# Gated attention and expert kernel: fewer first spins, W2's copies and the 12 sum earlier in their queues, and a last store in two parts

## What was changed

ScalarE copies W2's first two chunks of every batch ahead of the ReLU of the 21 part, in place of behind it (batch 0 already did). After a batch's last pair VectorE does the 12 sum ahead of the low copy of the 21 part. The spin has 19 turns in place of 36. The last 128 rows of the last tile are added and stored in two halves of 256 columns.

```diff
@@ ScalarE, expert(b)
                     h_hi_11(g)
-                    if g == 0:
+                    if p == 0:
                         w2_hi_of(b, 0)
                         w2_hi_of(b, 1)
                     h_hi(g, "21")
...
-                    if p == 0 and b:
-                        w2_hi_of(b, 0)
-                        w2_hi_of(b, 1)
@@ ScalarE, end
-            for j in range(TT):
-                act.wait_ge(res_ready, TT * (NT - 1) + j + 1)
-                act.dma_start(out[(NT - 1) * TB + j * P:(NT - 1) * TB + (j + 1) * P, :], x1f[:, j, :]
+            parts = [(j, 0, D) for j in range(TT - 1)] + [(TT - 1, 0, D // 2), (TT - 1, D // 2, D)]
+            for n, (j, c0, c1) in enumerate(parts):
+                act.wait_ge(res_ready, TT * (NT - 1) + n + 1)
+                act.dma_start(out[(NT - 1) * TB + j * P:(NT - 1) * TB + (j + 1) * P, c0:c1], x1f[:, j, c0:c1]
                               ).then_inc(out_stored, 16)
-            act.wait_ge(out_stored, 16 * (NT - 1) + 16 * TT)
+            act.wait_ge(out_stored, 16 * (NT - 1) + 16 * len(parts))
@@ VectorE, add_result(b, u)
-                    dve.scalar_tensor_tensor(x1f[:, j, :], bank[:, PROD_BANK[j] if u else j, :], gate_t4, x1f[:, j, :],
-                                             ALU.mult, ALU.add).then_inc(res_ready, 1)
+                    whole = j < TT - 1 or n < NT - 1
+                    for cols in (slice(0, D),) if whole else (slice(0, D // 2), slice(D // 2, D)):
+                        dve.scalar_tensor_tensor(x1f[:, j, cols], bank[:, PROD_BANK[j] if u else j, cols], gate_t4,
+                                                 x1f[:, j, cols], ALU.mult, ALU.add).then_inc(res_ready, 1)
@@ VectorE, expert(b), behind the pairs
                 g = NP * (b + 1) - 1
+                sum_h(g, "12")
                 h_lo(g, "21")
-                sum_h(g, "12")
                 h_lo(g, "12")
@@ TensorE, spin()
-                for _ in range(36):
+                for _ in range(19):
                     pe.transpose(bank[:, 0, 0:P], ident[:, :], ident[:, :])
```

## What the kernel has to compute

```python
q = x_q @ W_q
kv = x_kv @ W_kv
attn = softmax((q k^T + position_bias) / SCALE); y = attn v; return y @ W_proj
...
top1 = argmax(mean(x, axis=1) @ Wr + br)
h = relu(x @ W1[top1] + b1[top1])
out = h @ W2[top1] + b2[top1]
...
x = x + tanh(g_xattn[0]) * xattn(layernorm(x), ctx_1024, ...)
x = x + tanh(g_ffn[0]) * ffn(layernorm(x), ...)
```

## The kernel as it stood

| | us |
|---|---|
| timed, median of 3 | 2009.02 (2008.24 to 2009.05) |
| profiled execution | 2008.51 |
| its span | 2006.5 |
| TensorE busy | 1995.6 (99%) |
| VectorE busy | 1567.5 (78%) |
| ScalarE busy | 1292.0 (64%) |
| granted TensorE clock | 1.00 |
| last matmul starts | 2002.63 |
| VectorE adds the last tile's four results | 2001.09 to 2003.82 |
| ScalarE's queue issues its four stores | 2001.87 to 2004.18 |

### Profiler output for the unedited kernel

How to read it: one execution, slowest core, us unless ns; L and a number is a source line. 1 busy time by engine, 2 the same in 40 slices (tenths; PEclk the granted TensorE clock), 3 DMA queues, 4 the chain that set the end, 5 groups by cost and what they waited for, 6 DMA issues and landing times.

```text
span 2006.5 us, 37498 instructions
## 1 busy us (share of the span) xinstructions
PE 1995.6 (99%) x13956; PEld 1595.9 (80%) x13956; DVE 1567.5 (78%) x2524; ACT 1292.0 (64%) x2327; POOL 993.4 (50%) x995
## 2 busy tenths in 40 slices
PE   9999999999999999999999999999999999999999
PEld 8888877777777777777777777888888888888887
DVE  6454559999999999999999996677766766767773
ACT  3323259999999999999999996664434443433441
POOL 1121227777777777778777786552311312311220
PEclk9999999999999999999999999999999999999999
DMA  8666578545556656555655544883253253234223
GB/s 300 224 211 219 196 249 223 167 123 162 166 155 178 179 130 164 148 167 162 189 153 133 158 133 117 270 295 112 64 195 104 66 177 100 84 126 153 95 63 116
DMA packets 150884, 322.31 MB, mean 161 GB/s; under 512 B 15538, under 2 KB 48306, under 8 KB 149170
## 3 DMA queue, kind: packets, MB, share of 16 engines
q1 hardware_dynamic: 119378, 262.25, 44.6%
q10 hardware_dynamic: 31328, 57.68, 7.8%
HBM read 246.47 MB, written 73.40 MB: 159 GB/s over the span
## 4 chain that ended last, share of the span: by engine, by line
PE 96%; ACT 1%; DVE 1%; issue 1%; DMA 1%; SPq 0%; ACTq 0%; DVEq 0%; POOL 0%; POOLq 0%
PE bank L1535 23%; PE bank L1726 17%; PE bank L1702 14%; PE bank L1420 13%; PE bank L1436 12%; PE bank L1553 12%; PE bank L1619 3%; PE bank L1478 1%; PE bank L1638 1%; DMA y<-y_scr 1%; PE bank L1453 1%; DVE h_sum L1322 0%; PE bank L1444 0%; ACT xs L690 0%; SPq L411 0%
## 5 line engine op out<-in xcount | busy, mean ns | idle before, releaser
L1083 DVE CUSTOM_DVE_ANT_0 xs<-bank,bias_sb 128x1024 f32<-128x1024 f32 x512 | 609.6, 1220 | 30.6 <-PE bank L1436 30.2
L690 ACT ACTIVATE xs<-xs,exp_bias 128x1024 f32<-128x1024 f32 x512 | 582.3, 1143 | 11.4 <-DVE exp_bias L1083 9.1
L571 POOL TENSOR_SCALAR xs<-xs,inv_sum 128x1024 f32<-128x1024 f32 x512 | 569.7, 1127 | 25.2
L1535 PEld LDWEIGHTS bank<-ident,xs 128*128 128x128 f32 x4096 | 467.7, 140 | 101.1 <-issue 44.3
L1535 PE MATMUL bank<-ident,xs 128*128 128x128 f32 x4096 | 536.3, 274 | 3.3 <-ACT probsT L654 1.7
L1145 DVE COPY probsT<-bank 128x512 f32<-128x512 f32 x512 | 334.4, 684 | 20.4 <-PE bank L1535 20.4
L1436 PE MATMUL bank<-pack 128*128 128x512 f32 x1024 | 347.5, 430 | 0.1
L654 ACT ACTIVATE probsT<-bank 128x512 f32<-128x512 f32 x512 | 289.9, 594 | 75.2 <-PE bank L1535 66.7
L567 POOL TENSOR_TENSOR inv_sum<-row_sum,minus_one 128x2 f32<-128x2 f32 x256 | 178.9, 699 | 218.3 <-ACT xs L690 218.3
L1553 PE MATMUL bank<-probsT,v_sb 128*32 128x256 f32 x4096 | 247.3, 382 | 0.0
L605 POOL TENSOR_TENSOR w_sum<-w_raw,w_sum 128x256 f32<-128x256 f32 x32 | 38.7, 1209 | 321.6 <-DVE wb_lo L1239 320.3
(11 more groups left out here) (152 smaller groups left out, 3116.4 us busy)
## 6 DMA issues: line engine op xcount, KB each, us to landing
bias_sb<-bias SPq DMA_DIRECT2D x128, 512.0 KB, 5.7
pack<-q_scr SPq DMA_DIRECT2D x128, 256.0 KB, 5.8
pack<-k_scr SPq DMA_DIRECT2D x128, 256.0 KB, 6.4
w_raw<-W SPq DMA_DIRECT2D x128, 256.0 KB, 2.8
k_scr<-qk_out ACTq DMA_DIRECT2D x32, 512.0 KB, 3.7
q_scr<-qk_out ACTq DMA_DIRECT2D x32, 512.0 KB, 7.7
w_raw<-W1c SPq DMA_DIRECT2D x32, 512.0 KB, 3.6
xin<-x SPq DMA_DIRECT2D x8, 1024.0 KB, 7.5
```

What stands on the lines that cost most here:

```text
L571: pool.tensor_scalar(xs[:, k, :], xs[:, k, :], inv_sum[:, k:k + 1], 0.0, ALU.mult, ALU.add).then_inc(normalised, 1)
L690: act.activation(xs[:, i, :], xs[:, i, :], ACT.Exp, bias=exp_bias[:, i:i + 1], scale=-1.0, accum_out=row_sum[:, i:i + 1]).then_inc(exp_rea ...
L1083: dve.tensor_tensor_reduce(out=xs[:, j % NX, :], in0=scores_bank(j), in1=bias_sb[:, qt, :], scale=-INV_SCALE, scalar=3.4e38, op0=ALU.add, ...
L1535: last = pe.transpose(bank[:, pT_bank(h3, j, half), k * P:(k + 1) * P], xs[:, j % NX, kt * P:(kt + 1) * P], ident[:, :])
```

## Expected

The prediction took TensorE to bound the kernel, so each part was worth only the TensorE idling removed: 0.3 + 2.0 + 0.8 + 0.1 = 3.2 us off 2009.0, giving 2005.8 us, range 2003.6 to 2007.8.

## On the chip

About level: a run takes 0.21% less time than it did.

The changed kernel takes 2004.23 us (median, 2003.6 to 2006.02), the kernel before 2008.68 us in the same comparison: ratio 0.9979, 95% interval 0.9972 to 0.9986. That is 4.45 us by the medians, 0.21% faster. All comparisons leave out one execution of the kernel before that took 5176.61 us.

What follows compares the result with a forecast made beforehand.

Steps and rivals of the forecast that it cites:

- the bound: Whole kernel: time changes by no more than 0.2% either way, given a chance of 0.71.
- the full value of the spin: Kernel start: all of the 3 us from fewer turns is kept, total about 2003.2 us; no separate chance given.
- First pairs: Start of batches 1 to 3: W2's copies ahead of the 21 part remove TensorE's 0.68 us gap, 2.0 us in all.
- Last pairs: End of the experts' batches: two TensorE waits of 0.4 us for h_sum go, 0.8 us gained.
- Spin: Kernel start: 19 turns end about 3 us sooner, but VectorE holds the first value product and queries; 0.3 us kept.
- Last store: Kernel end: second half leaves no sooner, pays one more issue, for half the bytes; 0.1 us gained, a guess.
- The risk named for the slower side: Before the first value product: idling drops the clock, next 24 matmuls take 10.9 instead of 5.45 us, total 2011.3; slower 0.03.

## Looking back

### Why the prediction came out as it did

The main cause of the 4.45 us is that TensorE no longer waits for a PSUM bank at the ends and the beginnings of the experts' batches. With the order behind the last pair put back alone the kernel took 2006.48 us and its expert stretch 2.24 us more; with W2's copies put back alone it took 2006.64 us and the stretch 2.15 us more. (The first is the low copy of the 21 part ahead of the 12 sum on VectorE, the second W2's first two copies behind the ReLU of the 21 part on ScalarE.) The two orders together account for 4.22 of the 4.4 us by which the span became shorter: from the experts' second row in the chain to the start of the last matmul (the expert stretch) the profile has 648.62 us before and 644.40 us after.

Point by point:

- The prediction said 2005.8 us, in a range of 2003.6 to 2007.8, and gave 0.71 to a change within 0.2%. The measured 2004.23 us lies in the range and on the forecast side. The move, 0.21%, is just beyond the bound that it thought likeliest to hold, but its interval (0.14 to 0.28%) covers both sides. (The forecast called 2003.2, the time with the full value of the spin, the low end; its range starts at 2003.6.) That the time is in the range is in part luck: the low side was there for a spin worth its full 3 us, which did not come, and the last pairs, which brought the surplus, had no allowance.
- First pairs: forecast 3 x 0.68 = 2.0 us, measured 2.07 in the two traces and 2.15 with W2's copies put back. This term was right because it was read from the starts of the matmuls: 66 of them took 15.65 us where 14.97 were needed, and 14.97 after the change. (At 5.45 for 24 they are 14.99, a slip without weight.) The mechanism was right too. In batch 1 VectorE's 12 sum began at 1522.36 before, behind W2's low copies that had waited 1.22 us for ScalarE; after the change it began at 1520.69, of which 0.94 is the earlier start of the batch and 0.73 the shorter queue.
- Last pairs: forecast 0.8 us, measured 2.15, and 2.24 with the order put back. This is the step that failed, a mis-sized term with the right mechanism. It added up two waits of 0.4 us from the list of TensorE's matmul waits. All four batches lost time, 0.70, 0.39, 0.69 and 0.37 us by the leads in the two chains, and the list of weight-load waits showed it: 2.6 us in 4 waits. A matmul is drawn 0.39 us long while starts are 0.23 us apart, so up to 0.16 us of every gap, and the slower restart of 0.11 us behind it, is in no matmul's idle time; two gaps came out as zero. The two larger losses stand where VectorE's low copy just ahead took 1.06 and 1.05 us in place of 0.71 and 0.69. That they cause the larger losses was not tested. The missing 1.35 us are most of the 1.57 us between 2005.8 and 2004.23. Beside them the kernel before measured 2008.68 us in this comparison and 2009.02 earlier (0.34), and 0.23 came ahead of the experts; the spin and the store gave some 0.45 less than forecast.
- Spin: forecast 0.3 of the possible 3 us. The times show nothing: 4, 19 and 36 turns took 2003.89, 2004.23 and 2004.61 us, with ratios to the kernel before whose intervals overlap (0.9978, 0.9979, 0.9981), and their piece before the queries started at 29.48, 29.40 and 29.07 us. The reason was foreseen: the first value product needs a bank that VectorE frees only after it has measured x. In the trace after the change VectorE begins to measure x at 15.41, takes the bank from 18.40, and TensorE starts at 19.14 after a wait of 1.4 us. In the profile before, TensorE did not wait there, so the spin still counted a little: from VectorE's take to the piece before the queries are 11.22 us (18.19 to 29.41), and 10.97 to 11.01 in the seven other profiles. That is 0.2 us, near the forecast, but x came 0.2 us later in the changed kernel's profile and hid it; and with 36 turns in the changed kernel, which ran through in 6.21 us in place of 7.03, it was 10.97 too. One detail was off: 19 turns were put at 0.195 us each, the mean of 36, with an end near 5.2; they took 4.31 us, 0.23 each, and ended at 5.83.
- Last store: forecast 0.1 us gained, measured 0.06 us lost: 3.93 us from the last matmul's start to the end with halves (3.88 to 3.95 in six profiles), 3.87 and 3.85 us in one part.
- The risk named for the slower side, a drop of the clock in the idle time ahead of the first value product at a cost of 5.4 us, did not appear. The granted clock was 1.00 there, in the kernel with 4 turns as well, and the 24 matmuls behind it took 5.75 us (5.45 before) and not 10.9: the second started 0.34 us behind the first, the others some 0.23 us apart.

The low pace at the start is real and harmless here. With 4 turns TensorE's second to eleventh key matmul started 0.43 us apart and the later ones 0.23, though the granted clock column says 1.00 for the whole stretch. By the Trainium skill, "TensorE: Matmul & The Clock Gate", section "What's actually happening", the array stands at 1.2 GHz by default, sustained activity releases the full 2.4, and how many instructions fall to the low level varies from run to run. The starts agree, by their ratio of nearly two (0.43 to 0.23); so does the variation, as after 19 turns the second and third key matmul started 0.42 us apart in one profile (6.68, 7.10) and 0.23 us in another (6.13, 6.36).

What stays open: with 19 turns 11 of 50 executions lay more than 1.3 us above their kernel's median, with 4 or 36 turns in the same kernel none of 22, and in the kernel before, with 36, one of 70. Ten turns put into the idle time left 1 of 11. So the high executions turned up almost only with 19 turns, but neither that idle time nor the early pace is shown as the cause, and the runs with 4 turns and with the ten more were made on another chip than the rest of the experiments. The 0.23 us gained between 29 and 1354 us was not traced either; it is smaller than what profiles of these kernels differ by at the piece before the queries (29.07 to 29.97 us).

### What to carry to other kernels

Size a stall of TensorE by the starts of its matmuls, count times normal pitch against the stretch, and read both lists of waits for the cause only: that of the matmuls gave 0.8 us for 2.15 in the last pairs, and that of the weight loads, which had all four of these, put the three stalls of the first pairs under no engine. When two engines hand a PSUM bank back in order, put the operation that frees the bank ahead of the ones that wait for a third engine: here a 0.7 us sum stood behind a copy that could have waited, or that waited for another engine, and each case cost 0.3 to 0.7 us per batch. Before shortening work at the start, find what the next stage really waits for: here the load of x and its measuring, which no spin length from 4 to 36 turns touched.

### What the runs showed of the hardware

- In the rows read, a matmul that restarts behind a wait is followed by the next 0.34 us later in place of 0.23 us (1462.00 and 1462.34, 19.14 and 19.48): such a stall costs 0.11 us beyond its own length. The next weight load starts 0.11 us behind that of the restart (1462.00 and 1462.11), where loads otherwise start one matmul ahead of their own; so the 0.11 us may be a weight load that no matmul covers. This was not tested.
- A spin turn (128x128 float32) cost some 0.2 us while TensorE's pace was low: 19 turns took 4.31 us in the changed kernel and 3.79 us in another profile. In the kernel before 5 to 6 weight loads ran in each microsecond from 1.5 to 7.5 us and 10 in the next. The granted clock column showed 1.00 throughout.
- The granted clock was 0.89 on average between 285 and 300 us in one profile of the changed kernel with 36 turns: it stood at 0.50, its lower level, from 296 to 299 us and at 1.00 up to 295. TensorE had idled 1.61 us before 295.14. That execution, at 2003.7 us, was the fastest of its kernel: from 295.09 to 299.73 ScalarE's work on `xs` holds the chain that ended last, and the next piece of TensorE in it starts at 312.83, still 0.24 us ahead of the profile with 19 turns (313.07), where the lead was 0.33 at 284.89.
